# Expert results stored by another queue, and the last two dense layers in five uneven rounds

## What was changed

The stores of the slot results leave SyncE's queue and are issued by ScalarE, three pairs behind. SyncE's queue keeps the loads. The second weights come in eight transfers of 128 KB, two for each of pairs 8 to 11, in place of two of 512 KB at pair 10. The dense layers run in five rounds of 2, 4, 4, 4 and 2 tiles. VectorE's mix of the first two tiles moves: both stood before `unit_leak` of the last shared unit; now one stands behind that leak and one behind the unit's lower part. All of the first round's transposes come after `down(7)`; two tiles' stood before it.

```diff
+ROUNDS = ((0, 2), (2, 4), (6, 4), (10, 4), (14, 2))
+NR = len(ROUNDS)
+        def gathers_before(g, t):
+            return sum(t < n for t0, n in ROUNDS[:g])
+
+        def chunks_before(g):
+            return sum(n // 2 for t0, n in ROUNDS[:g])
+
+        def columns(g):
+            return slice(0, ROUNDS[g][1] * P)
...
 # SyncE
-            def load_second(c):
+            def load_second(j):
+                c, k = divmod(j, 4)
                 e.wait_ge(sems['f_l'], due(c + 1))
-                e.dma_start(fstage[:, c, :].rearrange('p (k n) -> p k n', n=D), kp('f_W2')[:, c * 4:c * 4 + 4, :]).then_inc(sems['ld_f'], 16)
+                e.dma_start(fstage[:, c, k * D:(k + 1) * D], kp('f_W2')[:, j, :]).then_inc(sems['ld_f'], 16)
             for s in range(PAIRS2):
-                if s >= 2:
-                    store_slots(s - 2)
...
-                if s == 10:
-                    load_second(0)
-                    load_second(1)
-            store_slots(PAIRS2 - 2)
-            store_slots(PAIRS2 - 1)
+                if s - 8 in range(FB // 2):
+                    load_second(2 * (s - 8))
+                    load_second(2 * (s - 8) + 1)
...
 # GpSimd
             def gather(g, t):
-                if g >= 1:
-                    e.wait_ge(sems[f'ld_g{t}'], 32 * g)
+                if gathers_before(g, t):
+                    e.wait_ge(sems[f'ld_g{t}'], 32 * gathers_before(g, t))
+                if g >= 2:
                     e.wait_ge(sems['fh'], due(FB * (g - 1) + t + 1))
-                if g >= 2:
                     e.wait_ge(sems['yT_t'], due(KD * (g - 1)))
...
 # ScalarE
-                e.wait_ge(sems['ld_f'], 16 * (2 if c < KD else 4))
+                e.wait_ge(sems['ld_f'], 16 * (KD if c < KD else KD + FB))
...
             for s in range(PAIRS2):
                 if s + 1 < PAIRS2:
                     slot_x(s + 1)
+                if s >= 3:
+                    store_slots(s - 3)
                 slot_leak(s)
...
             slot_h(PAIRS2 - 1)
+            store_slots(PAIRS2 - 3)
             slot_y(PAIRS2 - 2)
+            store_slots(PAIRS2 - 2)
             slot_y(PAIRS2 - 1)
+            store_slots(PAIRS2 - 1)
...
 # VectorE
             for n in range(EARLY, NU):
+                unit_leak(n)
                 if n == NU - 1:
-                    for t in range(2):
-                        mix_first(0, t)
-                        mix_second(0, t)
-                unit_leak(n)
+                    mix_first(0, 0)
+                    mix_second(0, 0)
                 unit_product(n)
                 unit_lower(n)
+            mix_first(0, 1)
+            mix_second(0, 1)
...
 # TensorE
             down(6)
             e.wait_ge(sems['hw'], NU - 1)
-            y_transpose(0, range(2))
             down(7)
...
-            y_transpose(0, range(2, TG))
+            y_transpose(0)
...
-            for g in range(G):
+            for g in range(NR):
                 for j in range(FB + 2):
                     if j < FB:
                         first(g, j)
-                    if j == FB and g + 1 < G:
+                    if j == FB and g + 1 < NR:
                         y_transpose(g + 1)
                     if j >= 2:
                         second(g, j - 2)
```

More of the change, by code:

```diff
@@ L443, in load_slots @@
                     load_tile(s, t, slot_row(s, t))
-            def store_slots(s):
-                e.wait_ge(sems['by'], due(s + 1))
-                e.dma_start(ydram.ap()[2 * s * P:(2 * s + len(tiles_of(s))) * P, :].rearrange('(t p) d -> p t d', p=P), yb[:, s % 2, 0:len(tiles_of(s)), :]).then_inc(sems[f'st_y{s % 2}'], 16)
             e.wait_ge(sems['tab'], 2)
@@ L673, in gather @@
             def gather(g, t):
-                if g >= 1:
-                    e.wait_ge(sems[f'ld_g{t}'], 32 * g)
+                if gathers_before(g, t):
+                    e.wait_ge(sems[f'ld_g{t}'], 32 * gathers_before(g, t))
+                if g >= 2:
                     e.wait_ge(sems['fh'], due(FB * (g - 1) + t + 1))
-                if g >= 2:
                     e.wait_ge(sems['yT_t'], due(KD * (g - 1)))
                 for r in range(2):
-                    e.indirect_dma_start(out=yg[:, g % 2, r, t, :], out_offset=None, in_=ydram.ap()[:, :], in_offset=bass.IndirectOffsetOnAxis(ap=yrow[:, g * TG + t, r:r + 1], axis=0)).then_inc(sems[f'ld_g{t}'], 16)
+                    e.indirect_dma_start(out=yg[:, g % 2, r, t, :], out_offset=None, in_=ydram.ap()[:, :], in_offset=bass.IndirectOffsetOnAxis(ap=yrow[:, ROUNDS[g][0] + t, r:r + 1], axis=0)).then_inc(sems[f'ld_g{t}'], 16)
             e.wait_ge(sems['tab'], 5)
@@ L683, in _ @@
                 e.wait_ge(sems[f'st_y{c}'], 16 * (PAIRS2 // 2))
-            for g in range(G):
-                for t in range(TG):
+            for g in range(NR):
+                for t in range(ROUNDS[g][1]):
                     gather(g, t)
@@ L904, in slot_y, with store_slots @@
                 e.activation(yb[:, s % 2, 0:n, :], bank[6 + s % 2][:, :].rearrange('p (t n) -> p t n', t=2)[:, 0:n, :], ACT.Copy).then_inc(sems['by'], 1)
+            def store_slots(s):
+                e.wait_ge(sems['by'], due(s + 1))
+                e.dma_start(ydram.ap()[2 * s * P:(2 * s + len(tiles_of(s))) * P, :].rearrange('(t p) d -> p t d', p=P), yb[:, s % 2, 0:len(tiles_of(s)), :]).then_inc(sems[f'st_y{s % 2}'], 16)
             e.activation(b2hl[:, :], b2r[:, :], ACT.Copy).then_inc(sems['b2_h'], 1)
@@ L930, in y_upper @@
                     e.wait_ge(sems['f1_t'], due(FB * g))
-                    e.activation(yT_h[:, k, :], bank[k][:, :], ACT.Copy).then_inc(sems['yT_h'], 1)
+                    e.activation(yT_h[:, k, columns(g)], bank[k][:, columns(g)], ACT.Copy).then_inc(sems['yT_h'], 1)
             y_upper(0)
-            for g in range(G):
+            for g in range(NR):
                 for j in range(FB):
@@ L939, in _ @@
                     else:
-                        e.wait_ge(sems['f2_c'], due(2 * g))
-                    e.activation(hh[:, j % 2, :], bank[4 + j % 2][:, :], ACT.Relu, bias=b1c[:, j:j + 1]).then_inc(sems['fh'], 1)
+                        e.wait_ge(sems['f2_c'], due(chunks_before(g)))
+                    e.activation(hh[:, j % 2, columns(g)], bank[4 + j % 2][:, columns(g)], ACT.Relu, bias=b1c[:, j:j + 1]).then_inc(sems['fh'], 1)
                     e.wait_ge(sems['fl'], due(FB * g + j - 1))
-                    e.activation(hw[:, j % 2, :], bank[4 + j % 2][:, :], ACT.Relu, bias=b1c[:, j:j + 1]).then_inc(sems['fr'], 1)
-                if g + 1 < G:
+                    e.activation(hw[:, j % 2, columns(g)], bank[4 + j % 2][:, columns(g)], ACT.Relu, bias=b1c[:, j:j + 1]).then_inc(sems['fr'], 1)
+                if g + 1 < NR:
                     y_upper(g + 1)
@@ L1374, in mix_first @@
             def mix_first(g, t):
-                i = g * TG + t
-                e.wait_ge(sems[f'ld_g{t}'], 32 * (g + 1))
-                e.wait_ge(sems['p'], due(2 * (g + 1)))
+                i = ROUNDS[g][0] + t
+                e.wait_ge(sems[f'ld_g{t}'], 32 * (gathers_before(g, t) + 1))
+                e.wait_ge(sems['p'], due(2 * (i // TG + 1)))
                 e.scalar_tensor_tensor(yg[:, g % 2, 0, t, :], yg[:, g % 2, 0, t, :], topw[:, i, 0:1], p_all[:, i, :], ALU.mult, ALU.add).then_inc(sems['ym'], 1)
             def mix_second(g, t):
-                i = g * TG + t
+                i = ROUNDS[g][0] + t
                 e.wait_ge(sems['ym'], due(i + 1))
@@ L1396, in y_lower @@
                     e.wait_ge(sems['yT_h'], due(KD * g + k + 1))
[L1397 to L1400, removed]
+                    e.tensor_tensor(yT_l[:, k, columns(g)], bank[k][:, columns(g)], yT_h[:, k, columns(g)].bitcast(F32), ALU.subtract).then_inc(sems['yT_l'], 1)
             y_lower(0)
-            for g in range(G):
+            for g in range(NR):
+                t0, n = ROUNDS[g]
+                coming = ROUNDS[g + 1][1] if g + 1 < NR else 0
                 for j in range(FB):
                     e.wait_ge(sems['fr'], due(FB * g + j + 1))
-                    e.tensor_tensor(hl[:, j % 2, :], hw[:, j % 2, :], hh[:, j % 2, :].bitcast(F32), ALU.subtract).then_inc(sems['fl'], 1)
-                    if g + 1 < G and 2 <= j < 2 + TG:
+                    e.tensor_tensor(hl[:, j % 2, columns(g)], hw[:, j % 2, columns(g)], hh[:, j % 2, columns(g)].bitcast(F32), ALU.subtract).then_inc(sems['fl'], 1)
+                    if 2 <= j < 2 + coming:
                         mix_first(g + 1, j - 2)
-                    if g + 1 < G and 3 <= j < 3 + TG:
+                    if 3 <= j < 3 + coming:
                         mix_second(g + 1, j - 3)
-                if g + 1 < G:
+                if g + 1 < NR:
                     y_lower(g + 1)
-                for c in range(2):
-                    i = g * TG + 2 * c
-                    e.wait_ge(sems['f2_c'], due(2 * g + c + 1))
+                for c in range(n // 2):
+                    i = t0 + 2 * c
```

(36 more changed lines are left out.)

## The computation

```python
y_all = einsum('etm,emh->eth', leaky(x @ w_gate) * (x @ w_up), w_down)   # M = 128, for 8 experts
y = sum over the two chosen experts of weight * y_all
y = y + (leaky(x @ sw_gate) * (x @ sw_up)) @ sw_down                      # shared, 2 units of 128
h = relu(y @ W1 + b1)                                                     # 256 -> 1024
x = x + h @ W2 + b2                                                       # 1024 -> 256
```

## The kernel as it stood

| | value |
|---|---|
| median of 3 runs | 499.8 us (494.9 to 502.2) |
| the profiled execution: own time / span | 494.77 us / 492.8 us |
| mean granted TensorE clock | 0.972 |
| TensorE matmul busy | 453.1 us (92%) |
| TensorE weight load busy | 400.7 us (81%) |
| VectorE / ScalarE / GpSimd busy | 340.3 / 259.5 / 285.0 us |
| DMA | 51.91 MB, mean 105 GB/s |
| stores `slot_y<-yb` | x19 of 256 KB, 2.3 us to landing |
| loads `xq<-slot_x` | x39 of 128 KB, 2.4 us to landing |
| loads of both dense weights | x4 of 512 KB, 5.5 us to landing |

### Its profile

One profiled execution on the slowest core, in us unless ns is written; L12 is line 12 of the kernel. 1 busy time (PEld: TensorE's weight loads), 2 busy tenths in 40 slices (PEclk: granted clock), 3 DMA queues, 4 the chain that ended last, 5 costly groups with the idle time before them and its releaser, 6 DMA issues.

```text
span 492.8 us, 11686 instructions
## 1 busy us (share of the span) xinstructions
PE 453.1 (92%) x4020; PEld 400.7 (81%) x4020; DVE 340.3 (69%) x864; ACT 259.5 (53%) x515; POOL 285.0 (58%) x305
## 2 busy tenths in 40 slices
PE   7676888999999999999998996899899699999996
PEld 4575777888899888988887885899898588888886
DVE  5788898888888888888864688558764445444422
ACT  3763566665666566766641233475664344444443
POOL 5779889897979889797835277321113270707000
PEclk9999899999999999999988789899999899999999
DMA  8661007437190911010111124755742121313101
GB/s 260 121 207 35 1 2 259 137 132 265 50 344 0 328 66 32 0 32 3 34 33 43 44 102 138 255 168 175 235 137 89 55 82 37 95 38 93 42 3 43
DMA packets 51391, 51.91 MB, mean 105 GB/s; under 512 B 6676, under 2 KB 48790, under 8 KB 51352
## 3 DMA queue, kind: packets, MB, share of 16 engines
q1 hardware_dynamic: 47732, 42.72, 27.7%
q0 software_dynamic: 3072, 8.39, 5.3%
q10 hardware_dynamic: 548, 0.28, 0.2%
HBM read 21.89 MB, written 29.49 MB: 104 GB/s over the span
## 4 chain that ended last, share of the span: by engine, by line
PE 45%; POOL 18%; DVE 11%; issue 11%; DMA 7%; ACT 4%; SPq 3%; POOLq 0%; DVEq 0%; ACTq 0%
PE bank L361 6%; PE bank L363 6%; PE bank L362 6%; PE bank L366 5%; PE bank L367 4%; POOL sim L645 4%; POOL pr L630 3%; PE bank L1854 3%; DMA xq<-slot_x 3%; POOL slot_x L665 3%; POOL rn L650 3%; DVE den L1148 2%; DVE qn L1142 2%; ACT oT_h L817 2%; POOL wu_l L617 2%
## 5 line engine op out<-in xcount | busy, mean ns | idle before, releaser
L680 POOL DMA_INDIRECT yg<-slot_y,yrow x32 | 33.7, 1054 | 58.0 <-issue 35.8
L650 POOL TENSOR_TENSOR rn<-sc,half 128x6 f32<-128x6 f32 (+1 forms) x48 | 60.1, 1274 | 2.8 <-DVE sc L1123 1.8
L1405 DVE TENSOR_TENSOR hl<-hw,hh 128x512 fp32r<-128x512 f32 x32 | 22.2, 693 | 55.8 <-ACT hw L943 55.8
L941 ACT ACTIVATE hh<-bank,late 128x512 fp32r<-128x512 f32 x32 | 22.0, 688 | 52.2 <-PE bank L1854 42.1
L665 POOL DMA_INDIRECT slot_x<-xs,posi x32 | 31.6, 986 | 18.2 <-issue 9.1
L366 PE MATMUL bank<-wout_h,oT_h 128*128 128x256 f32 x128 | 33.1, 296 | 6.6 <-DVE oT_l L1134 6.6
L361 PE MATMUL bank<-wqkv_h,xnT_h 128*128 128x384 f32 x96 | 35.4, 368 | 3.5 <-DVE sim L1109 2.8
L630 POOL TENSOR_TENSOR pr<-pe,rden 128x1024 f32<-128x1024 f32 x16 | 30.5, 1904 | 13.1 <-DVE rden L1151 12.3
L645 POOL TENSOR_TENSOR sim<-sim,mx 128x1040 f32<-128x1040 f32 x16 | 30.9, 1932 | 10.2 <-DVE mx L1112 10.1
L613 POOL TENSOR_TENSOR biasm<-bias,mneg 128x1040 f32<-128x1040 f32 x16 | 35.6, 2228 | 0.7 <-DMA bias<-rel_scratch 0.7
L669 POOL TENSOR_TENSOR w_l<-fstage,w_h 128x1024 fp32r<-128x1024 f32 x4 | 9.6, 2390 | 40.5 <-ACT w_h L832 40.5
(11 more groups left out here) (315 smaller groups left out, 1567.9 us busy)
## 6 DMA issues: line engine op xcount, KB each, us to landing
slot_x<-zrow SPq DMA_DIRECT2D x4, 4352.0 KB, 14.4
xq<-slot_x SPq DMA_DIRECT2D x39, 128.0 KB, 2.4
slot_y<-yb SPq DMA_DIRECT2D x19, 256.0 KB, 2.3
fstage<-in_f_W SPq DMA_DIRECT2D x4, 512.0 KB, 5.5
out<-p_all SPq DMA_DIRECT2D x8, 256.0 KB, 2.2
raw_out<-in_c_Wout SPq DMA_DIRECT2D x2, 512.0 KB, 7.3
xs<-in_x SPq DMA_DIRECT2D x1, 1024.0 KB, 8.5
stage<-in_m_wgate SPq DMA_DIRECT2D x8, 128.0 KB, 2.1
```

Of the source, the lines that this page charges most:

```text
L650: e.tensor_tensor(rn[:, lo:hi], sc[:, lo:hi], half[:, lo:hi], ALU.pow).then_inc(sems['rn'], 1)
L680: e.indirect_dma_start(out=yg[:, g % 2, r, t, :], out_offset=None, in_=ydram.ap()[:, :], in_offset=bass.IndirectOffsetOnAxis(ap=yrow[:, g ...
```

## A guess before measuring

TensorE was taken to set the pace in the slot loop. Terms of -2.0, -1.8 and +0.8 us sum to -3.0 us; from the median of 499.8 us, with a little for run spread, 495.5 us, range 488.5 to 500.5.

## Timing with the edit

Change in run time: -0.72%.

The kernel takes 491.98 us (median of 20 runs, 490.42 to 496.77) where the kernel before takes 496.98 us (20 runs beside them, 494.19 to 505.19). The ratio is 0.9928, 95% interval 0.9902 to 0.9953: 3.6 us faster (2.3 to 4.9).

The account below looks back on a forecast made before the run.

Parts of the forecast that it names:

- The slot loop: In the slot loop, loads running ahead and 128 KB weight pieces remove about 2 of TensorE's 2.4 us idle.
- Pieces of 128 KB for the second weights: In the slot loop, spreading these over four pairs should, with loads running ahead, remove about 2 us of idle time.
- Stores on ScalarE: ScalarE's twenty store issues, about 0.6 us each on SyncE's queue, fit its 0.77 us idle before the leak copy; charged nothing.
- Last slot copy to first dense matmul: Between slots and dense rounds, one tile's mix ahead of the product starts down(7) and the first round about 1.8 us earlier.
- Short rounds: In the dense layers, each two-tile round adds an estimated 0.4 us of idle, 0.8 us in all; steps halve to 1.4 us.
- The other way that the forecast named: Twenty pairs each 0.5 us longer, sixteen short steps each 0.3 us longer: 15 us added, near 511 us; slower given 0.05.

## Looking back

### Why the prediction was right, and which terms were off

The main cause of the gain is that the loads of slot rows are no longer issued behind stores that wait: with nothing but this order swapped on SyncE's queue the kernel took 3.2 us (1.5 to 4.9) less than before, of the 3.6 us that the whole change gained. Before, SyncE's queue took, for each pair, the store of an older pair, waited for ScalarE's copy to do so (18.1 us of such waits from 300 to 380 us), and only then issued the loads of the pair four ahead. The loads of the sixteenth pair were issued at 348.42 us and its transposition started at 352.84 us, 1.86 us late. Timeline before:

```profile
345.33 1.79 SPq L459 DMA_DIRECT2D fstage<-in_f_W  x2
347.16 0.51 SPq L447 DMA_DIRECT2D slot_y<-yb  x1
348.42 1.84 SPq L438 DMA_DIRECT2D xq<-slot_x  x2
...
352.84 0.66 PE L1755 MATMUL bank<-ident,xq 128*128 128x128 f32 x4 [1.86 <-DMA xq<-slot_x]
```

and after:

```profile
347.63 1.44 SPq L449 DMA_DIRECT2D xq<-slot_x  x2
...
356.24 0.60 PE L1769 MATMUL bank<-ident,xq 128*128 128x128 f32 x4
```

They are issued 8.6 us ahead of use instead of 4.4 us, of which 1.9 us was waiting. In this one pair the store's copy had ended in time, at 346.06 us; what held the queue was the issue of the two large weight transfers, 1.79 us. The waits for copies had left the loads too little lead to absorb it: with the stores moved away and the same two transfers kept, TensorE waited for no slot rows here.

From the first to the last transposition of slot rows, the five profiled kernels that keep the store ahead of the loads took 57.2, 58.5, 59.0, 58.3 and 59.6 us (mean 58.5). Five that free the loads took 54.6, 54.0, 55.3, 55.1 and 54.7 us (mean 54.7). That is 3.8 us, with no overlap. TensorE's waits ahead of these transpositions, inside the stretch, make up 2.8 us of it (mean 3.6 us against 0.8 us). Two statements swapped on SyncE's queue, loads before the store, with nothing moved to another engine, gave 55.1 us. So what mattered in the loop is the order on the queue, not which engine issues the stores.

It is not the only cause. In the kernels with four rounds the timed runs agree: freeing the loads measured 2.1, 3.2 and 5.7 us below before, and the kernels that did not free them 0.0 and 0.9 us above. With five rounds they do not separate it: the whole change with the stores put back still took 3.2 us less than before (1.4 to 4.9), and the five rounds with VectorE's new order alone 6.3 us less (3.7 to 8.9), though the profiles of these two are no shorter than before from the first slot transposition to the end (186.2 and 185.4 us against 185.4 us; 181.5 us with the whole change).

The timed runs show what goes with that surplus. The mean granted TensorE clock over all timed executions was 0.968 in the five kernels with five rounds (0.967 to 0.970 by kernel, 54 executions) and 0.962 in those with four (0.960 to 0.964, 113 executions, before included). Among 65 executions of the kernel before, 0.01 more clock went with 3.5 us less time. From these numbers I estimate the higher clock at 2.2 us. That the five rounds come with it is shown; by what way they do is not.

Point by point:

- **Range and direction.** The forecast was 495.5 us, 3.0 us below before by the sum of its terms and a little more for the spread of the runs. Measured were 491.98 us and a gain of 3.6 us (2.3 to 4.9). The remaining distance is the median of before, 499.8 us in the three runs at hand and 496.98 us in twenty. That the sum came so close is in part luck: both gains came out larger than forecast and so did the cost of the rounds, and the clock was in none of the terms.
- **The slot loop, forecast -2.0 us.** Right in kind and too small: 2.7 us between the two profiles, 3.8 us between the two groups of kernels. The forecast read one window, 340 to 364 us. There it holds: in the 24 us that answer to it TensorE's idle time fell from 2.40 to 0.37 us. It left out the wait of 0.87 us at 318.18 us, which went too.
- **Pieces of 128 KB for the second weights, credited with part of that.** Wrong. Alone they gave a ratio of 1.0000 and 58.5 us of slots, since with the store on the same queue a pair then took the queue 3.64 us against TensorE's 2.8 us.
- **Stores on ScalarE, charged with nothing.** Right in the loop: one costs its queue 0.37 us in idle time of 0.77 us, and with the stores moved alone the slots took 54.0 us. Behind the loop it costs about 0.5 us. The last store is issued ahead of ScalarE's first copy for the shared units, and in the two profiles of the whole change the first dense matmul stands 14.99 us behind the last slot copy, against 14.53 to 14.54 us in the three kernels with five rounds that leave the stores on SyncE's queue. "DMA: Bandwidth & Descriptors", a page of the Trainium skill, says under "Issuing engines are not separate DMA queues" that DMAs issued by several engines share the same DMA engines, and that only time on the issuing sequencer is saved. The traces agree: loads landed in 2.6 us (median) against 2.4 us before, so not sooner, and the gain came from issuing them earlier.
- **Last slot copy to first dense matmul, forecast -1.8 us**, because one tile's mix instead of two stands ahead of the last unit's product. The reason holds: the unit's down matmuls start 11.3 us behind the last slot copy in every kernel with the new order and the stores on SyncE's queue, against 13.25 to 13.48 us in every kernel with the old one, and 11.8 us with the whole change. But the stretch shrank by 2.8 us (17.83 to 14.99 us), and 1.1 us of that is the clock: with the old order a profile at full clock has 16.70 us, and it starts the down matmuls no earlier than before (13.25 us). The forecast saw the clock of 0.90 and gave it no term. The new order with four rounds has 16.74 us, since TensorE then waited 2.00 us for the fourth tile's mix, and left the time where it was (1.0019). It takes a first round of two tiles to use the earlier start.
- **Short rounds, forecast +0.8 us of idle time.** This step failed in size, 1.7 us net instead of 0.8 us: the dense part grew by 2.5 us (97.34 to 99.85 us), and 0.8 us came back at the end (4.05 to 3.27 us), where one pair of tiles is summed and stored instead of two. A steady step did halve, to 1.42 us. But a round also pays once for its bias matmuls, for the first passes of ScalarE, and for transposes. Eight steps of 2.82 us are 22.6 us of a round's 24.5 us, and eight of 1.42 us are 11.4 us of 13.55 us: about 2 us either way. Part of it moved rather than grew, as transposes of two more tiles now fall inside the dense part. The last round ends in a chain of its own; the chain that ended last, after, without its rows of under 0.1 us:

```profile
489.14 0.25 PE bank L1868 x2
489.50 0.47 ACT hh L955
489.97 0.37 ACTq L56
490.37 0.43 DVE hl L1419
490.85 0.51 PE bank L1868 x2
491.38 0.69 DVE p_all L1429
```

With four tiles TensorE had matmuls to fill this; its chain before shows nothing but matmuls from 470 us up to 488.72 us.

- **The other way that the forecast named, near 511 us**, by 0.5 us more for each pair and 0.3 us more for each short step. Neither came: a pair that waits for nothing took 2.8 us before and after, and the short step 1.42 us, half of 2.82 us.

What the five rounds are worth in time is not settled. By the traces, the stretch from the last slot copy to the end is 117.9 us in four profiles with five rounds (117.6 to 118.1) and 119.2 us in the six with four (118.2 to 120.1), so 1.4 us. Most of this is the clock again: the one profile with four rounds at full clock has 118.2 us, level with the whole change (118.1 us). By timed runs they gave 6.3 us alone (3.7 to 8.9) and 3.2 us with the pieces (1.4 to 4.9). With the loads already freed they gave 2.4 us between medians on one chip, and across the groups of runs the whole change did not beat stores and pieces alone (0.9928 against 0.9886). The terms don't add up within these intervals. That freed loads shorten the slot loop and, with four rounds, the time is shown by trace and by timed runs; the exact split of the 3.6 us of the whole change between the loads, the rounds and the clock is open.

### What to carry to other kernels

On a queue that issues both loads and stores, put the load of the next buffer ahead of the store that waits for a result, or give the two separate queues; read how far ahead of its use each load is issued, not how busy the queue is. A first round cut short starts earlier only by as much as its inputs arrive earlier, and each extra round costs its fixed part again (about 2 us here, against 1.42 us for a step of it). Before a shorter stretch of matmuls is credited to a new order, look at its granted clock: here 1.1 us of 2.8 us was the clock. Before a gain of 1% is judged by one profile, compare lengths of stretches that the change touches, since untouched code varied by as much (5.0 us here).

### What the runs showed of the hardware that was not expected

Code that no kernel changed moved the time as much as the change did, and TensorE's clock moved with it. In the profiled execution after, the granted clock from 20 to 40 us is 0.84, and the first projection matmul at 12.71 us takes 0.69 us; before they are 1.00 and 0.44 us. The first matmul of `pT` with `v_own` starts at 52.34 us instead of 46.90 us. The whole change profiled again showed the same (0.86, 0.69 us, 52.07 us). Windows of both kernels, 20 to 40 us, before and then after:

```profile
20.00:40.00 20.00, 13.14 (x138) 11.48 (x138) 16.28 (x43) 12.55 (x23) 16.42 (x20) 1.00 0.63 160
```

```profile
20.00:40.00 20.00, 17.09 (x154) 16.06 (x153) 14.05 (x40) 12.78 (x23) 13.37 (x19) 0.84 0.66 163
```

The clock has two levels, 1.2 and 2.4 GHz, so 0.84 means some of this stretch at the lower one; TensorE had been less busy in the 20 us before it (13.71 us against 15.47 us). The page "TensorE: Matmul & The Clock Gate" of the Trainium skill says, in its part on the clock gate, that the throttled level is the default and activity releases it, which agrees with these rows as far as they go. The clock is not all of it: in the kernel with the loads first and four rounds the same window has 0.83, and there the first matmul of `pT` starts at 48.32 us. What brings the rest of the 5 us was not tested.

The clock between slots and dense layers differed too. From 380 to 400 us it was 1.00 in all five profiles with five rounds. It was 0.83 to 0.91 in five of the six with four rounds, and 1.00 in the sixth, the eight pieces alone. In three of those six the first dense matmul took 0.76 us instead of 0.47 us, and their dense part was 98.3 to 98.6 us long instead of 97.3 us. The timed runs agree with the profiles: on one chip, side by side, the mean granted clock was 0.961 in the kernel before, 0.960 with the new order and four rounds, and 0.968 with the new order and five rounds. So the new order alone does not bring the higher clock, and with the five rounds it comes; why it does was not tested.
